# Other places for the weight loads of tile groups in SyncE's queue, and one scatter of results fewer

**Profiler page.** One profiled execution on the slowest core, in us unless ns is written; L12 is line 12 of the kernel. 1 busy time (PEld: TensorE's weight loads), 2 busy tenths in 40 slices (PEclk: granted clock), 3 DMA queues, 4 the chain that ended last, 5 costly groups with the idle time before them and its releaser, 6 DMA issues.

```text
span 1179.1 us, 15038 instructions
## 1 busy us (share of the span) xinstructions
PE 1044.4 (89%) x4660; PEld 775.3 (66%) x4660; DVE 763.2 (65%) x1528; ACT 680.2 (58%) x2208; POOL 202.0 (17%) x312
## 2 busy tenths in 40 slices
PE   0225678899999999999999999999999999999898
PEld 0124567788888888888888888865554555445456
DVE  4666677767677776866767676537656666447464
ACT  5878888889888787877867676611111110013243
POOL 1000000000000000001011010023223322137774
PEclk9966879999999999999999999999999999999999
DMA  9999999999999988989899978578888888899830
GB/s 377 427 428 427 427 405 422 400 425 398 378 390 394 386 330 341 368 314 329 338 349 352 356 290 332 179 234 301 282 286 287 281 272 293 278 314 309 264 105 19
DMA packets 74641, 385.75 MB, mean 327 GB/s; under 512 B 10140, under 2 KB 32894, under 8 KB 58176
## 3 DMA queue, kind: packets, MB, share of 16 engines
q1 hardware_dynamic: 53280, 355.93, 79.3%
q0 software_dynamic: 9312, 22.84, 6.5%
q10 hardware_dynamic: 11968, 6.01, 1.9%
HBM read 370.87 MB, written 15.95 MB: 328 GB/s over the span
## 4 chain that ended last, share of the span: by engine, by line
PE 66%; DMA 16%; ACT 11%; SPq 2%; issue 2%; DVE 2%; POOL 0%; DVEq 0%; ACTq 0%
PE bank L962 37%; PE bank L977 21%; DMA raw<-in_adj 14%; ACT discard L611 10%; PE bank L1008 1%; PE bank L1022 1%; PE bank L1105 1%; PE bank L1121 1%; SPq L442 1%; DMA turned<-in_adj_t 1%; DMA raw<-in_pack 1%; PE banks_two L1071 1%; SPq L439 1%; DVE turned L740 1%; DVE prod L740 1%
## 5 line engine op out<-in xcount | busy, mean ns | idle before, releaser
L611 ACT ACTIVATE discard<-raw 128x512 bf16<-128x512 f32 x920 | 564.8, 616 | 52.1 <-DMA raw<-in_adj 50.9
L962 PE MATMUL bank<-turned,g 128*128 128x256 f32 x2120 | 491.2, 389 | 7.7 <-DVE turned L740 7.3
L962 PEld LDWEIGHTS bank<-turned,g 128*128 128x128 f32 x2120 | 411.2, 195 | 66.3 <-DVE turned L740 8.9
L740 DVE STREAM_TRANSPOSE turned<-raw 128x1024 f32<-128x1024 f32 x265 | 308.3, 1210 | 53.4 <-DMA raw<-in_adj 50.3
L977 PE MATMUL bank<-turned,g 128*128 128x512 f32 x608 | 284.0, 606 | 7.6 <-DMA turned<-in_adj_t 6.8
L977 PEld LDWEIGHTS bank<-turned,g 128*128 128x128 f32 x608 | 109.2, 192 | 112.7 <-issue 103.1
L611 ACT ACTIVATION_READ_ACCUMULATOR discard<-raw 128x1 f32 x920 | 172.7, 188 | 0.0
L494 POOL TENSOR_TENSOR pairs<-part 128x16 f32<-128x16 f32 x32 | 6.7, 208 | 673.3 <-ACT discard L611 673.3
L962 PE MATMUL bank<-prod,g 128*128 128x256 f32 x464 | 113.6, 389 | 5.6 <-DVE prod L740 5.6
L962 PEld LDWEIGHTS bank<-prod,g 128*128 128x128 f32 x464 | 89.8, 195 | 20.2 <-DVE prod L740 7.6
L569 POOL DMA_INDIRECT out<-raw,turned x88 | 88.5, 1005 | 43.9 <-issue 23.8
(11 more groups left out here) (133 smaller groups left out, 682.6 us busy)
## 6 DMA issues: line engine op xcount, KB each, us to landing
raw<-in_adj SPq DMA_DIRECT2D x128, 2048.0 KB, 10.2
turned<-in_adj_t SPq DMA_DIRECT2D x152, 512.0 KB, 4.6
xs<-in_x POOLq DMA_DIRECT2D x32, 256.0 KB, 6.1
raw<-in_pack SPq DMA_DIRECT2D x88, 80.5 KB
sorted_rows<-no_row POOLq DMA_DIRECT2D x22, 262.0 KB, 12.0
prod<-sorted_rows ACTq DMA_DIRECT2D x22, 262.0 KB, 6.4
out<-raw,turned POOLq DMA_INDIRECT x88
turned<-in_L_ffn_W POOLq DMA_DIRECT2D x2, 512.0 KB, 8.9
```

What stands on the lines that cost most here:

```text
L611: nc.scalar.activation(discard[:, k % 2, :], raw[:, n % RAW, i, :], ACT.Copy, accum_out=part[:, s % 2, u, i, q:q + 1])\
L740: nc.vector.transpose(dst, src[:, :, :, p[2] % TQ, :]).then_inc(piece_turned, 1)
L962: ins = nc.tensor.matmul(bank[:, HROWS * u:HROWS * u + HROWS], g[:, t, b, :], slot(p)[:, b, :], start=(b == groups[0] and i in opens), sto ...
```

**Starting point.**

| what | us |
|---|---|
| device time, median of 3 runs | 1178.66 (1177.89 to 1179.41) |
| the profiled execution's own time | 1180.88 |
| its span | 1179.1 |
| PE busy | 1044.4 (89% of the span) |
| POOL busy | 202.0 (17%), of it 88.5 in the 88 scatters of results |
| chain that ended last, by engine | PE 66%, DMA 16%, ACT 11%, SPq 2%, issue 2%, DVE 2% |
| idle time of PE before L977, 1030 to 1180 us, put down to DMA of a piece | 6.8 (3 times, the longest 4.4) |
| DMA share, 1080 to 1090 and 1090 to 1100 us | 0.84 and 0.78 |
| DMA share, 1126 to 1136 us | 0.43 |
| granted clock, 1105 to 1116 and 1126 to 1136 us | 0.86 and 0.87 |
| granted clock, 1080 to 1100 us | 1.00 |

**Task.**

```python
# x (8192, 128), adj (8192, 8192), all float32; E = 32 experts, HID = 32
def gnn(H, A, W):
    d = jnp.sum(A, axis=1) ** (-0.5)
    return relu((d[:, None] * A * d[None, :]) @ H @ W)

def ffn(xf):                                   # each row goes to one expert
    idx = argmax(xf @ router_w.T + router_b)
    h = relu(einsum('nd,ndh->nh', xf, W1[idx]) + b1[idx])
    return relu(einsum('nh,nhd->nd', h, W2[idx]) + b2[idx])

x = x + gnn(layernorm(x), adj, gnn_W)
x = x + ffn(layernorm(x))
```

**Modification.** For k >= 7 the place of group k's weight loads in SP's list is worked out from 5 (k - 5) // 4 in place of k - 5, which is the spacing of the groups themselves, with 8 in place of 6 as its offset. With `PLACED` = 120 and `FIRST_GROUP` = 127 the loads of groups 0 to 6 stay behind the pieces 129, 131, ..., 141. Before, groups 7 to 15 stood behind piece 143 and groups 16 to 21 behind 144, 145, ..., 149. After, groups 7 to 12 stand behind 143, groups 13 to 16 behind 145 to 148, group 17 behind 150, and groups 18 to 21 behind 151. POOL issues 87 scatters in place of 88, and the waits at SP's end count 87. The wait of DVE on an earlier scatter (ring of 7) concerns full groups only and is unchanged.

```diff
-            AHEAD = 6
+            AHEAD = 8
             loads_at = {}
             for k in range(GROUPS):
-                at = PLACED + 9 + 2 * k if k < RING else max(PLACED + 9 + 2 * RING, FIRST_GROUP + AHEAD + k - RING + 2)
+                at = PLACED + 9 + 2 * k
+                if k >= RING:
+                    at = max(PLACED + 9 + 2 * RING, FIRST_GROUP + AHEAD + 5 * (k - RING + 2) // 4)
                 loads_at.setdefault(min(at, end), []).append(k)
             for i, p in enumerate(phase2):
                 load_piece(p)
@@
             for i in range(RES_RING):
-                sp.wait_ge(res_out[i], 16 * TG * len(range(i, GROUPS, RES_RING)))
+                sp.wait_ge(res_out[i], 16 * sum(min(TG, TILES - TG * k) for k in range(i, GROUPS, RES_RING)))
@@
             for k in range(GROUPS):
                 pool.wait_ge(r_res, k + 1)
-                for j in range(TG):
+                for j in range(min(TG, TILES - TG * k)):
                     pool.indirect_dma_start(out=out, in_offset=None, in_=res[k % RES_RING][:, D * j:D * j + D],
```

**Outcome.** About level: a run takes 0.18% less time than it did.

The changed kernel took 1176.82 us (median of 18 runs, 1173.06 to 1180.09), the kernel before 1178.77 us (median of 18 runs, 1175.49 to 1180.59): ratio 0.9982, with a 95% interval of 0.9973 to 0.9990. The profiled execution of the changed kernel took 1176.73 us with a span of 1175.0, so 1.7 us of the device time lie outside the span, as in the profiled execution of before (1180.88 against 1179.1). That execution of before was itself 2.1 us above its median, so the two spans differ by more (4.1 us) than the medians do (1.95 us).

The account below looks back on a forecast made before the run. PE's path was taken to bound the kernel, 1179.1 - 10.3 + 1 = 1169.8 us, with POOL's scatters and about 2 us of landing as a close floor at 1169.3. The forecast was 1169.5 us, range 1167 to 1175.

Parts of the forecast that it names:

- PE gains 10.3 us, because the pieces come in time: PE from piece 144 on: earlier issue removes 6.8 us of idleness and 3.5 us of slow multiplication, 10.3 us in all.
- The weights that are now sent later cost about 1 us, so that PE's path ends at 1169.8 us: Weights of groups 13 to 21: 17 and 18 arrive about when PE wants them; 1 us allowed, 1179.1 - 10.3 + 1 = 1169.8.
- the strongest way to a slower kernel: Weights of groups 17 to 21 land several us late, waits halve the clock, end near 1182 us; slower by over 0.2%: 0.05.
- POOL's scatters run without a gap whatever PE does, and end at 1167.3 us without the 88th: POOL's result scatters: 1.29 us each without a gap, last ending at 1168.58, or 1167.3 without the 88th.
- About 2 us for landing behind them make a floor of 1169.3 us: Behind POOL's last scatter: about 2 us for landing, as the last output took, sets a floor of 1169.3 us.
- The span was used as the time: Whole kernel: PE's end was reckoned from the span's 1179.1 us, and the forecast time was 1169.5 us.
- Leaving out the 88th scatter is worth at most about 1 us: POOL's last scatter: its chain hid behind the dense strips until now, so omitting it gains at most about 1 us.

**Why the prediction was wrong.**

The main cause of the small gain: POOL's chain of result scatters, with the drain of POOL that ends the block, sets the end of the changed kernel. It ended at 1174.7 of a span of 1175.0 us. With the scatters of the last seven of the 22 groups left out, the changed kernel took 1167.94 us in place of 1176.82, while the kernel before stayed at 1178.69 with the same scatters left out.

- *PE gains 10.3 us, because the pieces come in time.* Right. The kernel before idled 6.8 us before three late pieces, and two of them ran at 3.6 to 3.7 us in place of 1.88, in stretches with a mean granted clock of 0.86 and 0.87. After the change no piece was waited for and the clock from 1105 to 1116 us was 1.00. From piece 143, the last before the two lists of SyncE differ, to the dense strips PE took 28.1 us in place of 39.3, and with the scatters of the last seven groups left out of both kernels the medians differed by 10.75 us. How close 10.3 comes is in part chance, since in another execution with the old places that stretch took 36.3 us. The delay lay in the order of SyncE's list and the time it takes to issue, which per group of weights stayed as it was: 3.42 us before (30.78 us for nine) and 3.44 after (20.64 us for six).
- *The weights that are now sent later cost about 1 us, so that PE's path ends at 1169.8 us.* Not seen: behind 1097 us PE waited for no weights in the changed kernel, and the strongest way to a slower kernel, late weights for groups 17 to 21, each wait for them halving the clock, did not come about. Nor was each wait followed by half the pace: in the kernel before, the piece behind a wait of 0.93 us took 1.98 us. PE's path ended earlier than forecast: with the scatters of the last seven groups left out, the changed kernel's span was 1165.4 us.
- *POOL's scatters run without a gap whatever PE does, and end at 1167.3 us without the 88th.* Right in kind: they ended at 1167.56. That it is so close is luck, for the chain moves as a whole from one execution to the next. It started at 1053.17 us in the changed kernel; with the 88th scatter alone left out it started at 1052.52 and ended at 1165.51, and with the weight loads alone moved (88 scatters) it started at 1050.51 and ended at 1166.03.
- *About 2 us for landing behind them make a floor of 1169.3 us.* This is the step that failed. The writes did land fast: SyncE had seen them by 1168.9, 1.3 us behind the last scatter. But the block does not end with the landing. POOL's drain at its end was over only at 1174.7, 7.1 us behind the last scatter, and all other engines stood still for it, SyncE for 6.0 us. The 2 us were taken from a plain output store of SyncE, which is another queue; SyncE's own drain took 7 ns. The trace of the kernel before had the number: there POOL's drain ran from 1153.7 for 22.1 us, to 1175.8, and 3.3 us were all that PE could gain in that execution before POOL took over. With only the 88th scatter left out another execution had 6.0 us of room (1172.7 of 1178.7).
- *The span was used as the time.* The terms were added up on the span, but the device time lies 1.7 us above the span (1176.73 against 1175.0, and 1180.88 against 1179.1). From 1169.3 one comes to the measured time by 0.3 us for later scatters, 5.1 for the drain, 0.3 for the end of the block and 1.7 outside of the span: 1176.7.
- *Leaving out the 88th scatter is worth at most about 1 us.* By itself it was worth nothing that can be measured (1178.28 us against 1178.42, ratio 0.9998, 0.9989 to 1.0007), since POOL does not set the end while PE is late. Behind the move it lies on the path, but its price stays open: with the move alone the kernel took 1177.43 us, ratio 0.9988 (0.9974 to 1.0001), and the whole change 0.9982 (0.9973 to 0.9990).

The rule that the record of a scatter is not its end is known. The Trainium skill, "Perfetto Trace Analysis", section "DMA Instruction — SWDGE (GPSIMD)", says that the profiler's end of such an instruction is the last descriptor written, not the data moved. This case agrees, with landing seen up to 1.3 us behind the record, and shows a second and longer tail, the drain.

**What to carry to other kernels.**

When a gain on one engine's path is forecast, look for the next chain to the end and follow it through the drains and the barrier of the block, not only to its last busy instruction; here the drain ended 7.1 us behind the last scatter, and POOL's chain hid 8.9 of 10.75 us. Leaving out work of the suspected engine in both kernels shows at once how much a change is worth and how much of it is hidden. And add terms that were read on the span to the span, then go over to the device time by the difference that the profiled execution shows.

**What the runs showed of the hardware.**

The drain of POOL at the end of the block ended 7.1 to 7.2 us behind the last scatter's record with 87 and 88 scatters (1174.7 against 1167.56 in the changed kernel, 1175.8 against 1168.58 in the kernel before), but 4.9 us behind it with 60 (1133.0 against 1128.08 in the changed kernel with the scatters of seven groups left out, 1136.3 against 1131.40 in the kernel before without them). The kernel also has a drain of POOL in its middle, behind the last four scatters of the sorted rows, which follow 11.2 us of idleness. In the kernel before, the last of these scatters and that drain are:

```profile
1035.29 0.95 POOL L559 DMA_INDIRECT sorted_rows<-raw,turned  x1 [0.30 <-issue]
...
L565 POOLq DRAIN  x1: 10010/10010/10010, 1032.6 to 1032.6; - x1
```

It ended at 1042.6, 6.4 us behind the record, so such a tail stood in the trace of before in a second place. The tail is not constant, and the number of scatters just before the drain does not order it: 6.4 us behind four, 4.9 behind 60, 7.1 behind 87. What sets it stays open. The other engines' drains at the end of the block took 0.7 us (ACT, DVE), 1.2 us (PE) and 7 ns (SyncE). What the drain costs behind a long list of indirect DMAs has to be read from the trace.
